# The low half of a block's Gelu values on VectorE: four instructions of 512 columns in place of two of 1024

## The chip, the cores and the metric

The kernel runs on one core of a Trainium2 chip. The metric is the device time of one execution in microseconds (us). TensorE (PE in the profile; PEld is its weight load), VectorE (DVE), ScalarE (ACT), GpSimd (POOL) and SyncE (SP, which here only issues DMAs) each run their own list of instructions in order, and wait for each other through semaphores.

## What is computed

A transformer layer in three parts on `x` of 32 x 256 x 128 (8192 tokens of 128 values): half a mixture-of-experts feed-forward, an attention with 16 heads of 8 values whose scores are formed over the sequence, and the feed-forward again.

```python
x = x + 0.5 * ffn(layernorm(x))     # 8 experts, the best 2 of each token, and a shared one
x = x + attention(layernorm(x))
x = x + 0.5 * ffn(layernorm(x))

def ffn(xf):
    for e in range(8):
        h = gelu(xf @ w1[e] + b1[e])                        # 128 -> 512
        out = out + combine[:, e:e + 1] * (h @ w2[e] + b2[e])   # 512 -> 128
    return out + gelu(xf @ ws1 + bs1) @ ws2 + bs2           # the shared expert
```

## The kernel before

**Precision.** Every product of the feed-forward is made of three bf16 products: a float32 value is split in a high half (bf16) and a low half (what is left, as bf16), and high x high, high x low and low x high are added up. For a Gelu value in `g32` (float32) the high half is read in place, as the upper 16 bits; the low half is `gl = g32 - high`, which VectorE makes. That instruction is what the change touches.

**Blocks.** The feed-forwards run as 120 blocks of 512 token slots each: 32 blocks of the shared expert ("S" in `ORDER`) and 88 of routed tokens ("R"), each of the latter in two units of 256 slots with an expert of their own. `ORDER` writes them out: 8 S, three groups of R (44 blocks), 16 S, three groups of R (44), 8 S. The eight attention passes, one for each chunk of 1024 tokens, run beside the blocks in the middle, from about the 26th to the 86th.

**One block n** goes through these steps (HC = 4 pieces of 128 hidden values, `j`):
- PE `up(n)`, L654 to L656: for each `j` three matmuls of 512 columns (six of 256 in a routed block) into a PSUM bank `hps`.
- ACT `gelus(n)`, L796: for each `j` a Gelu of 128 x 512 (two of 128 x 256 in a routed block) from the bank to `g32[:, n % 2, j]`; it adds one to `gelu_done`.
- DVE `split_block(n)`, L1109: two subtractions of 128 x 1024, each behind two of the block's Gelus; each adds one to `lo_done`.
- PE `down(n)`, L678 to L680: 48 matmuls of 128 columns, 12 for each `j`; before `j` = 0 and `j` = 2 it waits for `lo_done`.
- The result goes out by ACT (`take_y`, L805, routed) or is added to `X` by DVE (`add_shared`, L1064, shared).

**Order on the engines.** It is written by hand, in steps of one block. PE runs `up(n + 2)`, small work, `down(n + 1)`, small work. ACT runs `gelus(n + 2)`, small work, `take_y(n + 1)`, small work. DVE runs `add_shared(n)`, small work, `split_block(n + 2)`, small work. So a block's low halves are made while PE is in `down` of the block before, and are wanted one `up` later. The small work is placed by the tables `START` and `PLANS`, in half steps: layer norm statistics (L890 to L909, which end in `nmr`), the normalising on ACT (L760, `xn`), the turning of `xn` on PE (L582), the gate (L589), the routing (L923 to L970), the group's tables (L992 to L1036), and, in an attention pass, `out` on PE (L631), `att_add` on DVE (L1102, waits for `att_done`) and then `stats1`. In the plan of a pass (`MIDDLE`) `out` is at half step 12 and `att_add` and `stats1` at 13: on DVE they stand right behind a `split_block`.

**GpSimd** issues all scatters of tokens to their slots (L525) and all gathers back (L539, `yg`), 16 DMAs for each chunk, in the order of `SENDS`. The last eight chunks' gathers stand at the end of it; they wait for the stored results of the group that they gather from.

Of the kernel before, what the change touches and what calls it, by code (L numbers as in the profile page):

```python
# [10 lines left out]
ALU = mybir.AluOpType  # L11
# [58 lines left out]
def macaron_block(nc, x, wq, wk, wv, wo, gate_w, gate_b, w1, b1, w2, b2, ws1, bs1, ws2, bs2, out):  # L70
    batch, seq, dim = x.shape
    experts, _, hidden = w1.shape
    HC = hidden // P
# [34 lines left out]
    with ExitStack() as ctx:  # L108
        def sb(name, shape, dt=F32):
            return ctx.enter_context(nc.sbuf_tensor(name, shape, dt))  # L110

        def sem(name):
            return ctx.enter_context(nc.semaphore(name))
# [40 lines left out]
        g32 = sb("g32", [P, 2, HC, BLOCK])  # L154
        gl = sb("gl", [P, 2, HC, BLOCK], BF16)
# [83 lines left out]
        up_done, gelu_done = sem("up_done"), sem("gelu_done")  # L239
        lo_done, down_done = sem("lo_done"), sem("down_done")  # L240
# [55 lines left out]
        def routed(n):  # L296
            return BLOCKS[n][0] == "R"

        def routed_until(n):
            return sum(1 for m in range(n) if routed(m))  # L300

        def shared_until(n):
            return n - routed_until(n)
# [17 lines left out]
        def top_half(values):  # L321
            return values.bitcast(BF16).rearrange("p (n h) -> p n h", h=2)[:, :, 1]

        def top_halves(values):
            return values.bitcast(BF16).rearrange("p j (n h) -> p j n h", h=2)[:, :, :, 1]
# [226 lines left out]
        def _(pe):  # L552
# [87 lines left out]
            def at_expert(weights, e, cols):  # L640
                return weights[:, bass.ds(e, 1), cols].rearrange("p a d -> p (a d)")
# [17 lines left out]
            def down(n, es):  # L659
                g = n % 2  # L660
                bank = yps[g]
                tiles = BT // len(es)
                if n >= 2 and routed(n - 2):
                    pe.wait_ge(y_ready, routed_until(n - 1))
                elif n >= 2:
                    pe.wait_ge(y_added, shared_until(n - 1))
                for h, e in enumerate(es):
                    own = slice(h * tiles, (h + 1) * tiles)
                    pe.matmul(bank[:, own, :].rearrange("p t d -> p (t d)"), at_expert(sel, e, slice(0, P)),  # L669
                              b2rep[:, own, :].rearrange("p t d -> p (t d)"), start=h == 0, stop=False)  # L670
                for j in range(HC):
                    if j % (HC // 2) == 0:
                        pe.wait_ge(lo_done, n * 2 + (1 + j // (HC // 2)))
                    cols = slice(j * P, (j + 1) * P)
                    for t in range(BT):
                        e = es[t // tiles]
                        gh = top_half(g32[:, g, j, t * P:(t + 1) * P])
                        pe.matmul(bank[:, t, :], gh, at_expert(w2h, e, cols), start=False, stop=False)  # L678
                        pe.matmul(bank[:, t, :], gh, at_expert(w2l, e, cols), start=False, stop=False)  # L679
                        last = pe.matmul(bank[:, t, :], gl[:, g, j, t * P:(t + 1) * P], at_expert(w2h, e, cols), start=False,  # L680
                                         stop=j == HC - 1 and t == BT - 1)
                last.then_inc(down_done, 1)
# [39 lines left out]
            for n in range(FIRST_STEP, LAST_STEP):  # L722
                if 0 <= n + 2 < TOTAL:
                    if n + 2 == 0:
                        pe.wait_ge(w_lo, 2)
                        pe.wait_ge(b2_ready, 3)
                        pe.wait_ge(const_ready, 3)
                        pe.wait_ge(wT_sb, 4)
                    if opens_group(n + 2):
                        pe.wait_ge(table_ready, BLOCKS[n + 2][1] + 1)  # L730
                        pe.wait_ge(w_lo, 2 * NX)
                    experts_of[n + 2] = expert_of(n + 2)
                    up(n + 2, experts_of[n + 2])
                parts(2 * n)
                if 0 <= n + 1 < TOTAL:
                    down(n + 1, experts_of[n + 1])
                parts(2 * n + 1)
# [115 lines left out]
        def _(dve):  # L853
            class Order:
                n = 0
# [199 lines left out]
            class Added:  # L1055
                n = 0
# [47 lines left out]

            def split_block(n):
                g = n % 2
                for j in range(0, HC, 2):
                    dve.wait_ge(gelu_done, n * HC + (j + 2))
                    dve.tensor_tensor(gl[:, g, j:j + 2, :], g32[:, g, j:j + 2, :], top_halves(g32[:, g, j:j + 2, :]), ALU.subtract)\  # L1109
                        .then_inc(lo_done, 1)  # L1110

            def parts(h):
                for L, s, at in due(h):
# [41 lines left out]
            for n in range(FIRST_STEP, LAST_STEP):  # L1155
                if 0 <= n < TOTAL and not routed(n):
                    add_shared(n)
                parts(2 * n)
                if 0 <= n + 2 < TOTAL:
                    split_block(n + 2)  # L1160
                parts(2 * n + 1)
# [24 lines left out]
```

## Time and profile before

| | |
|---|---|
| median of 3 runs | 934.0 us (931.93 to 934.83) |
| the profiled execution | 935.53 us |
| its span, first to last instruction | 933.8 us |
| PE busy | 815.9 us, 87% |
| DVE busy | 659.1 us, 71%, of which the two subtractions of a block (240 in all) 289.7 us |
| ACT busy | 547.8 us, 59% |
| PE idle for `gl` | 27.1 us in 8 places |
| mean granted clock of TensorE | 0.949 |

The profile lists for each engine its instructions, the idle time before them and what ended it; a timeline gives them in order of time, with like ones in a row merged. An instruction's duration on DVE or ACT reaches into the next one's: like instructions in a row start at smaller distances than they last. The granted clock of TensorE is given as a share: 1.00 is 2.4 GHz, 0.50 is 1.2 GHz.

### The profile page before, as it was taken

To read this page: it belongs to the slowest core of one execution; us is meant where nothing else is said; L and a number is where in the kernel's file an instruction comes from. 1 tells how busy PE (TensorE), PEld (TensorE's weight loads), DVE (VectorE), ACT (ScalarE), POOL (GpSimd) and SP (SyncE) were. 2 spreads that over 40 slices of the span, in tenths; PEclk is the share of its full clock that TensorE was granted. 3 is DMA by queue.
4 is the path that set the end of the run, shared out by engine and by line. 5 is a ranking of instruction groups with operands and counts; after the bars stand their busy time and mean duration, and the time that the engine had idled before them with its cause. 6 is when DMAs were issued, how large, how long until landed. Compare 5 with 4: busy or idle time off the path is not lost.

```text
span 933.8 us, 28785 instructions
## 1 busy us (share of the span) xinstructions
PE 815.9 (87%) x9547; PEld 722.7 (77%) x9578; DVE 659.1 (71%) x1902; ACT 547.8 (59%) x1256; POOL 568.0 (61%) x543
## 2 busy tenths in 40 slices
PE   2477899999549999999989999997999999999992
PEld 2355689998449898989767778897898899899771
DVE  6885976778156888787588789887866646566674
ACT  3544476785426767667644656665766666666540
POOL 3577707665772377642448774775070777777775
PEclk9967999999869999999999999998999999999996
DMA  7935435576424464634443343553443676689632
GB/s 223 285 103 126 137 75 136 141 163 153 121 60 121 100 146 109 136 93 106 117 92 89 80 123 94 117 123 88 92 113 107 152 152 150 158 188 184 151 106 82
DMA packets 232794, 118.87 MB, mean 127 GB/s; under 512 B 141586, under 2 KB 223313, under 8 KB 232657
## 3 DMA queue, kind: packets, MB, share of 16 engines
q1 hardware_dynamic: 216270, 83.44, 37.2%
q0 software_dynamic: 16384, 33.59, 14.6%
q8 instruction: 88, 1.44, 0.7%
q14 instruction: 52, 0.40, 0.2%
HBM read 25.99 MB, written 59.51 MB: 92 GB/s over the span
## 4 chain that ended last, share of the span: by engine, by line
PE 56%; DVE 18%; issue 8%; POOL 8%; ACT 7%; DMA 2%; SPq 1%; ACTq 0%; POOLq 0%; DVEq 0%
PE yps L678 8%; PE yps L679 7%; PE yps L680 7%; PE hps L655 7%; PE hps L656 7%; PE hps L654 7%; POOL yg L539 4%; PE c L622 3%; POOL slots_in L525 3%; PE c L589 3%; ACT xn L760 3%; DVE gl L1109 3%; ACT g L796 3%; DVE st L890 3%; PE c L582 2%
## 5 line engine op out<-in xcount | busy, mean ns | idle before, releaser
L525 POOL DMA_INDIRECT slots_in<-xhl,idx x256 | 281.7, 1100 | 229.9 <-DVE idx L970 130.9
L796 ACT ACTIVATE g<-hps,b1t 128x256 f32<-128x256 f32 (+1 forms) x832 | 350.0, 519 | 111.8 <-PE hps L656 109.6
L1109 DVE TENSOR_TENSOR gl<-g 128x1024 bf16<-128x1024 f32 x240 | 289.7, 1223 | 156.5 <-ACT g L796 154.5
L678 PE MATMUL yps<-w2h,g 128*128 (+1 forms) x1920 | 337.7, 222 | 27.1 <-DVE gl L1109 27.1
L539 POOL DMA_INDIRECT yg<-slots_out,gix x256 | 277.6, 1084 | 126.7 <-issue 76.8
L679 PE MATMUL yps<-w2l,g 128*128 (+1 forms) x1920 | 337.1, 222 | 0.0
L680 PE MATMUL yps<-w2h,gl 128*128 (+1 forms) x1920 | 337.0, 222 | 0.0
L655 PE MATMUL hps<-xT,w1h 128*128 128x256 bf16 (+1 forms) x832 | 245.6, 295 | 2.3 <-issue 0.7
L656 PE MATMUL hps<-xT,w1l 128*128 128x256 bf16 (+1 forms) x832 | 245.2, 295 | 0.0
L654 PE MATMUL hps<-xT,w1h 128*128 128x256 bf16 (+1 forms) x801 | 233.6, 292 | 4.4 <-issue 2.4
L678 PEld LDWEIGHTS yps<-w2h,g 128*128 128x128 bf16 x1920 | 191.1, 100 | 33.7 <-issue 24.5
L679 PEld LDWEIGHTS yps<-w2l,g 128*128 128x128 bf16 x1920 | 191.3, 100 | 4.6 <-issue 0.3
L680 PEld LDWEIGHTS yps<-w2h,gl 128*128 128x128 bf16 x1920 | 191.1, 100 | 0.0
L805 ACT ACTIVATE yout<-yps 128x512 f32<-128x512 f32 x88 | 52.4, 596 | 157.9 <-PE yps L680 157.9
L654 PEld LDWEIGHTS hps<-xT,w1h 128*128 (+1 forms) x832 | 83.1, 100 | 29.1 <-issue 9.9
L656 PEld LDWEIGHTS hps<-xT,w1l 128*128 (+1 forms) x832 | 82.9, 100 | 26.0 <-issue 3.6
L760 ACT ACTIVATE xn<-X,nmr,rstd 128x128 f32<-128x128 f32 x192 | 76.5, 481 | 43.5 <-DVE nmr L909 35.6
L655 PEld LDWEIGHTS hps<-xT,w1h 128*128 (+1 forms) x832 | 82.8, 100 | 21.0 <-issue 2.8
L1049 DVE SCALAR_TENSOR_TENSOR X<-yg,wts,X 128x128 f32<-128x128 f32 x256 | 70.0, 346 | 35.1 <-DMA yg<-slots_out,gix 33.7
L582 PE MATMUL c<-idf,xn 128*128 128x128 f32 x192 | 30.5, 302 | 35.0 <-ACT xn L760 33.8
L582 PEld LDWEIGHTS c<-idf,xn 128*128 128x128 f32 x192 | 23.4, 153 | 37.1 <-ACT xn L760 20.4
L669 PE MATMUL yps<-b2rep,sel 96*128 96x256 bf16 (+1 forms) x208 | 46.5, 292 | 0.0
(140 smaller groups left out, 666.9 us busy)
## 6 DMA issues: line engine op xcount, KB each, us to landing
slots_out<-yout SPq DMA_DIRECT2D x88, 256.0 KB
slots_in<-xhl SPq DMA_DIRECT2D x16, 512.0 KB, 3.4
slots_in<-zero SPq DMA_DIRECT2D x54, 128.0 KB
X<-in_L_attn_x_dram SPq DMA_DIRECT2D x8, 512.0 KB, 4.5
wst<-in_L_ffn_w_dram SPq DMA_DIRECT2D x16, 256.0 KB, 4.5
slots_in<-xhl,idx POOLq DMA_INDIRECT x256
yg<-slots_out,gix POOLq DMA_INDIRECT x256
out_dram<-X SPq DMA_DIRECT2D x32, 128.0 KB
```

Of the source, the lines that this page charges most:

```text
L525: pool.indirect_dma_start(xbuf[:, :], bass.IndirectOffsetOnAxis(idx[:, f % 2, a:a + 1], 0), xhl[:, f % 2, a % TILES, :], None).then_inc(sc ...
L539: pool.indirect_dma_start(yg[:, k % 2, a, :], None, ybuf[j][:, :], bass.IndirectOffsetOnAxis(gix[:, c, a:a + 1], 0))\
L582: last = pe.transpose(bank[:, t, :], xn[:, n % 2, h * HALF + t, :], idf[:, :])
L654: pe.matmul(bank[:, own], at_expert(w1h, e, cols), xT[:, slot, 0, own], start=True, stop=False)
L655: pe.matmul(bank[:, own], at_expert(w1h, e, cols), xT[:, slot, 1, own], start=False, stop=False)
L656: last = pe.matmul(bank[:, own], at_expert(w1l, e, cols), xT[:, slot, 0, own], start=False, stop=True)
L678: pe.matmul(bank[:, t, :], gh, at_expert(w2h, e, cols), start=False, stop=False)
L679: pe.matmul(bank[:, t, :], gh, at_expert(w2l, e, cols), start=False, stop=False)
L680: last = pe.matmul(bank[:, t, :], gl[:, g, j, t * P:(t + 1) * P], at_expert(w2h, e, cols), start=False, stop=j == HC - 1 and t == BT - 1)
L760: last = act.activation(xn[:, g, t, :], X[:, c * TILES + t, :], ACT.Identity, bias=nmr[:, g, t:t + 1], scale=rstd[:, g, t:t + 1])
L796: last = act.activation(g32[:, n % 2, j, own], hps[j][:, own], ACT.Gelu, bias=b1t[:, bass.ds(e * HC + j, 1)])
L1109: dve.tensor_tensor(gl[:, g, j:j + 2, :], g32[:, g, j:j + 2, :], top_halves(g32[:, g, j:j + 2, :]), ALU.subtract)\
```

## The change

`split_block` makes four subtractions of 128 x 512 instead of two of 128 x 1024. Each waits for one Gelu piece instead of two, and adds one to `lo_done`. `down` waits for `lo_done` before each of its four pieces `j` instead of before `j` = 0 and `j` = 2. The values are the same.

```diff
                 for j in range(HC):
-                    if j % (HC // 2) == 0:
-                        pe.wait_ge(lo_done, n * 2 + (1 + j // (HC // 2)))
+                    pe.wait_ge(lo_done, n * HC + (j + 1))
                     cols = slice(j * P, (j + 1) * P)
...
             def split_block(n):
                 g = n % 2
-                for j in range(0, HC, 2):
-                    dve.wait_ge(gelu_done, n * HC + (j + 2))
-                    dve.tensor_tensor(gl[:, g, j:j + 2, :], g32[:, g, j:j + 2, :], top_halves(g32[:, g, j:j + 2, :]), ALU.subtract)\
-                        .then_inc(lo_done, 1)
+                for j in range(HC):
+                    dve.wait_ge(gelu_done, n * HC + (j + 1))
+                    dve.tensor_tensor(gl[:, g, j, :], g32[:, g, j, :], top_half(g32[:, g, j, :]), ALU.subtract).then_inc(lo_done, 1)
```

On DVE in the first attention pass, where the block's low halves stand ahead of `att_add` (`X<-c`) and the statistics (`st`, `mv`, `ve`), the kernel before has:

```order
L1109 TENSOR_TENSOR gl<-g 128x1024 [waits gelu_done] x2
L1102 TENSOR_TENSOR X<-c,X 128x512 [waits att_done] x2
L890 BN_STATS st<-X 128x6 [waits att_added]
L890 BN_STATS st<-X 128x6 x7
L893 BN_AGGR mv<-st 128x2 [waits dve_order]
L893 BN_AGGR mv<-st 128x2 x7
L895 TENSOR_SCALAR ve<-mv 128x8 [waits dve_order]
```

and the changed kernel, whose line numbers are one lower from here on:

```order
L1108 TENSOR_TENSOR gl<-g 128x512 [waits gelu_done] x4
L1101 TENSOR_TENSOR X<-c,X 128x512 [waits att_done] x2
L889 BN_STATS st<-X 128x6 [waits att_added]
L889 BN_STATS st<-X 128x6 x7
L892 BN_AGGR mv<-st 128x2 [waits dve_order]
L892 BN_AGGR mv<-st 128x2 x7
L894 TENSOR_SCALAR ve<-mv 128x8 [waits dve_order]
```

The last instruction ahead of `att_add` is half as long, and nothing has changed its place.

On PE in `down` of a routed block, at the step from `j` = 0 to `j` = 1 (`yps<-w2h,gl` is the last matmul of `j` = 0), the kernel before has:

```order
L680 MATMUL yps0<-w2h,gl 128x128
L678 REGISTER_ALU
L678 MATMUL yps0<-w2h,g32 128x128
L679 REGISTER_ALU
L679 MATMUL yps0<-w2l,g32 128x128
```

and the changed kernel:

```order
L679 MATMUL yps0<-w2h,gl 128x128
L677 REGISTER_ALU [waits lo_done]
L677 MATMUL yps0<-w2h,g32 128x128
L678 REGISTER_ALU
L678 MATMUL yps0<-w2l,g32 128x128
```

The wait rides on an instruction that was there already; no instruction has moved.

## Rows read from the trace of the kernel before

**Rows 1.** The profile page, busy us (share of span) and instructions of each engine.

```profile
PE 815.9 (87%) x9547; PEld 722.7 (77%) x9578; DVE 659.1 (71%) x1902; ACT 547.8 (59%) x1256; POOL 568.0 (61%) x543
```

**Rows 2.** Page, costliest groups: busy, mean ns | idle before, releaser.

```profile
L1109 DVE TENSOR_TENSOR gl<-g 128x1024 bf16<-128x1024 f32 x240 | 289.7, 1223 | 156.5 <-ACT g L796 154.5
L678 PE MATMUL yps<-w2h,g 128*128 (+1 forms) x1920 | 337.7, 222 | 27.1 <-DVE gl L1109 27.1
```

**Rows 3.** Waits of PE, 277.5 to 744 us: total us, times, longest.

```profile
PE c L582 <- ACT xn L760: 15.0, 8, 2.2
PE c L622 <- DVE prob L1093: 5.2, 1, 5.2
PE yps L678 <- DVE gl L1109: 3.7, 4, 2.2
```

**Rows 4.** Waits of POOL, 744 to 934 us.

```profile
POOL yg L539 <- issue: 38.4, 126, 0.3
POOL yg L539 <- DMA slots_out<-yout: 4.6, 2, 4.3
```

**Rows 5.** Timeline of DVE: start us, us, instruction, count [idle before].

```profile
94.89 0.68 DVE L868 TENSOR_TENSOR w2l<-wst,w2h 128x512 bf16<-128x512 f32 x1
95.49 2.35 DVE L1109 TENSOR_TENSOR gl<-g 128x1024 bf16<-128x1024 f32 x2
97.76 0.15 DVE L980 CAST arow<-asum 128x1 f32<-128x1 bf16 x1
```

**Rows 6.** Timeline of DVE in the second attention pass.

```profile
353.59 1.23 DVE L1109 TENSOR_TENSOR gl<-g 128x1024 bf16<-128x1024 f32 x1 [2.40 <-ACT g L796]
355.05 1.23 DVE L1109 TENSOR_TENSOR gl<-g 128x1024 bf16<-128x1024 f32 x1 [0.23 <-ACT g L796]
356.19 1.28 DVE L1102 TENSOR_TENSOR X<-c,X 128x512 f32<-128x512 f32 x2
...
362.43 0.24 DVE L909 SCALAR_TENSOR_TENSOR nmr<-mv,rstd 128x8 f32<-128x8 f32 x1
```

**Rows 7.** Timeline of ACT: first pass, second (two rows), sixth, eighth.

```profile
316.25 3.19 ACT L760 ACTIVATE xn<-X,nmr,rstd 128x128 f32<-128x128 f32 x8 [0.23 <-DVE nmr L909]
...
362.71 3.19 ACT L760 ACTIVATE xn<-X,nmr,rstd 128x128 f32<-128x128 f32 x8 [0.33 <-DVE nmr L909]
365.80 0.58 ACT L805 ACTIVATE yout<-yps 128x512 f32<-128x512 f32 x1
...
600.01 3.19 ACT L760 ACTIVATE xn<-X,nmr,rstd 128x128 f32<-128x128 f32 x8 [0.66 <-DVE nmr L909]
...
700.68 3.19 ACT L760 ACTIVATE xn<-X,nmr,rstd 128x128 f32<-128x128 f32 x8 [0.24 <-DVE nmr L909]
```

**Rows 8.** Timeline of DVE in the fifth pass, beside shared blocks.

```profile
542.76 1.40 DVE L1049 SCALAR_TENSOR_TENSOR X<-yg,wts,X 128x128 f32<-128x128 f32 x5
544.13 2.52 DVE L1109 TENSOR_TENSOR gl<-g 128x1024 bf16<-128x1024 f32 x2
```

**Rows 9.** Waits of PE for `gl` at 100 to 200, 270 to 280, 510 to 520 us.

```profile
PE yps L678 <- DVE gl L1109: 0.6, 2, 0.4
PE yps L678 <- DVE gl L1109: 9.4, 1, 9.4
PE yps L678 <- DVE gl L1109: 0.6, 1, 0.6
```

**Rows 10.** Timeline of DVE at 256 to 278 us.

```profile
255.91 2.19 DVE L1049 SCALAR_TENSOR_TENSOR X<-yg,wts,X 128x128 f32<-128x128 f32 x8 [18.73 <-DMA yg<-slots_out,gix]
...
275.45 2.38 DVE L1109 TENSOR_TENSOR gl<-g 128x1024 bf16<-128x1024 f32 x2
```

**Rows 11.** Timeline of DVE at 631 to 636 us, ahead of PE's longest wait.

```profile
631.18 2.35 DVE L1109 TENSOR_TENSOR gl<-g 128x1024 bf16<-128x1024 f32 x2
```

**Rows 12.** Stretches: us, busy (instructions) of PE, PEld, DVE, ACT, POOL; clock, DMA.

```profile
319.50:322.90 3.40, 3.40 (x30) 2.99 (x31) 2.91 (x23) 2.33 (x4) 2.58 (x3) 1.00 0.62 156
366.80:370.20 3.40, 3.40 (x19) 2.31 (x18) 2.99 (x22) 1.76 (x4) 2.48 (x4) 0.50 0.46 128
```

## The prediction

> **What bounds the kernel now.** Read the page first: PE is busy 87% of the span, DVE 71%, ACT 59% [rows 1]. So an engine that has time left makes the low halves, and the question is where PE waits for them, at first or second hand. The costliest groups give the first answer: PE stood idle 27.1 us for `gl`, DVE 156.5 us ahead of its own subtractions for Gelus [rows 2]. DVE's 156.5 us say that in many blocks DVE stands ready when a Gelu ends; what follows on DVE then starts one whole subtraction after the block's last Gelu.
>
> Then the stretches. From about 277 us to 744 us PE has hardly another wait than three: 15.0 us in 8 places for ACT's `xn` (one in each attention pass), 5.2 us for the attention's probabilities, 3.7 us in 4 places for `gl` [rows 3]. A wait that is shortened there moves all that comes behind. From 744 us to the end GpSimd is the path: it issues gathers with nothing but 0.3 us between them, 126 times, and waits for stored results only 4.6 us in 2 places [rows 4]. It starts when PE's last block of a group is stored, so all that PE gains before 744 us moves the end, and what it gains later moves nothing. Between 200 and 277 us PE stands idle because DVE stands idle, 18.73 us, for gathered rows [rows 10]; what PE gains before that is kept only as far as it brings the scatters and gathers forward.
>
> **What an instruction costs.** Alone a subtraction of 128 x 1024 lasts 1223 ns [rows 2]; one of 128 x 512 of the same kind (float32 less bf16 to bf16) lasts 0.68 us [rows 5]. In a row they start closer together than they last: the 512 one 0.60 us before its follower (94.89 to 95.49), a pair of 1024 in 2.27 us (95.49 to 97.76), 1.135 each [rows 5]. So where DVE has Gelus waiting, a block takes 4 x 0.60 = 2.41 us in place of 2.27, some 0.14 us more; where DVE waits for the last Gelu, what stands behind starts 1.135 - 0.60 = 0.53 us earlier. Both over 120 blocks: DVE's work grows by some 17 us, under 2% of the span, on an engine with 29% left.
>
> The durations alone say something dearer: 2 x 0.68 - 1.223 = 0.14 us for a pair, 0.28 for a block. This is what the Trainium skill (VectorE: DVE Perf Modes, "The TRN2 errata — SBUF-src ops pay a fixed extra latency per instruction") holds against the change: a fixed latency lies between instructions, one large tile pays it once and small ones each time; by its formula, (N + 151) / 0.96 ns, a pair of 512 is an estimated 157 ns dearer. The trace agrees with the durations, not with the distances in a row; by the page the sum below would come out some 0.4 us worse.
>
> The waits that are added on PE ride on matmuls or register instructions that are there. They cost nothing that the trace shows for the two waits of before; I take zero, and the bound is that each of the 240 new ones could stop PE for one matmul's step, which the order of the pieces hardly allows: a piece of `down` keeps PE longer than the 0.60 us in which DVE makes the next one (the matmuls of L678, which lie all through `down`, fill 337.7 us [rows 2]: over 120 blocks of four pieces 0.70 us each). Nothing is queued behind a longer wait, since a piece is ready earlier or 0.14 us later than in the pair.
>
> **Part 1, the attention passes.** Behind the block's last Gelu follow on DVE: `gl` 1.23 us, `att_add`, statistics, `nmr`; then ACT's `xn` starts, then PE's turning, for which PE waits [rows 6, 3]. With the last piece half as long `att_add` starts 0.53 us earlier, at 355.66 in place of 356.19; in the timeline PE's `out` is over by then. `nmr` comes 0.53 us earlier too. But ACT is late next: it has just ended the Gelus of another block, and stood idle for `nmr` only 0.33 us in the second pass, 0.23 in the first, 0.24 in the eighth [rows 7]. Instructions on ACT overlap by 0.10 us (`xn` ends at 365.90, the next starts at 365.80 [rows 7]), so a pass gains its idle time and 0.10, at most 0.53. For the seven passes beside routed blocks (seven such idle times, from the first pass's 0.23 to the eighth's 0.24; six of them, all but the sixth pass's 0.66, come to 1.53) that is 1.53 + 6 x 0.10 + 0.53 = **2.66 us**. The fifth pass gains nothing: DVE comes late to the block's Gelus, at 544.13 behind a combine [rows 8], and four pieces from there end when the pair did.
>
> **Part 2, PE's own waits for `gl`.** Where DVE is late with a block, PE starts with the first piece, 0.60 us after DVE's start instead of 1.135, so each wait loses up to 0.53 us. The 9.4 us wait at 277 us ends with DVE's pair at 275.45 [rows 9, 10] and gives 0.53. (The one before it, behind the 18.73 us, gives none: the next wait eats it.) Of the four after 277 us the one of 2.2 gives 0.53; the one of 0.6 some 0.4, since DVE has worked through one more block ahead of it; the other two, 0.9 together, 0.7. Before 200 us there are two, 0.6 together [rows 9]; DVE works through block after block there and is some 0.4 us later itself: 0.2. Sum **2.4 us**.
>
> **Part 3, what gets longer.** PE's wait of 5.2 us [rows 3] hangs on a pair that DVE works through without a wait at 631.18, ahead of the softmax [rows 11]: **0.14 us** more. In some 40 of the 120 blocks DVE has all four Gelus waiting and ends 0.14 us later; elsewhere PE wants these halves later than that, and I count nothing.
>
> **Part 4, the clock.** After PE's wait in a pass the granted clock fell to 0.50 (1.2 GHz) in four of the eight passes, for 3.4 us, as at 366.80; in the others, as at 319.50, it stayed at 1.00 (2.4 GHz). PE got through 19 matmuls in such a stretch and 30 at full clock [rows 12]. A fall costs 11/30 of 3.4, 1.25 us, at least, and 1.7 at most; I take 1.5. The waits ahead get 0.3 to 0.5 us shorter, from about 1.9 to about 1.5 us. That can take away none to four of these falls, or, since waits of one length were followed by both, add some: from +3 to -6 us. I take one fall less, **1.5 us**, the low side, since no row shows at what length it stops.
>
> **The sum.** 2.66 + 2.4 - 0.14 + 1.5 = 6.4 us. The profiled execution took 935.53 us, with a span of 933.8; it would take 929.1. The median of the runs is 1.5 us below it, so I forecast 934.0 - 6.4 = **927.6 us**.
>
> **The rivals.**
> - *The clock goes with the waits.* All four falls vanish: 4 x 1.5 instead of 1.5, 934.0 - 4.9 - 6.0 = 923.1 us. For it: the pass with the shortest wait shows no fall. Against: the one with the longest shows none either. 0.18.
> - *The gain is eaten.* ACT's idle ahead of `xn` is all that a pass has (0.33, 0.23, 0.24 [rows 7]), and any small delay of the Gelus, or one fall of the clock more, takes it; only Part 2 stays: 934.0 - 2.4 + 0.14 + 1.5 = some 933 us. For it: the gains are small pieces, and ACT's work stands right ahead of each. Against: nothing in Part 1 counts more than ACT's own idle time. 0.22.
> - *DVE becomes the path* (slower). The distance of 0.60 us is read from instructions that do not wait for ACT. If a piece with a wait of its own takes much longer to start, DVE falls behind the Gelus, which come every 0.73 us in a routed block (its two subtractions, each behind two pieces of Gelu, start at 353.59 and 355.05 [rows 6]). From a distance of 0.85 us on (four pieces, 3.4 us, less three Gelus, 2.2 us, against 1.23 now) the last piece ends later than today, and every pass pays. At 1.1 us a pass pays 4.4 - 2.2 - 1.23, about 1.0 us, seven times, and the pair of Part 3 twice that: 934.0 + 9 - 2 = 941 us. Against it: DVE starts right behind the Gelu that it waited for, and the wait is one that the pair has too. 0.08.
> - That fewer instructions change than said is excluded by the order: four pieces stand in each place of two, and nothing else has moved.
>
> **How the numbers follow.** The forecast's own case (924.5 to 931) has 0.52, the others 0.18, 0.22 and 0.08. Faster by over 0.3%, 2.8 us, which is about what a measurement of this kernel can tell from no change, means below 931.2: 0.52 + 0.18 = 0.70. Within it: 0.22. Slower, above 936.8: 0.08. The range leaves out the lower part of the first rival and the slower one: 922.5 to 933.5.
>
> **What would show it.** Subtractions of 128 x 512 x480, 0.69 us each and 0.60 apart in a row; DVE busy some 675 us. PE's waits for `xn` in the passes 12 to 13 us instead of 15.0, and ACT's idle ahead of `xn` near zero in seven of them: Part 1. PE's waits for `gl` after 277 us at 1.5 to 2 us instead of 3.7: Part 2. Fewer stretches at 0.50: Part 4. Wrong would be: `xn` starting when it did, PE's new waits with idle time of their own at the second to fourth piece, or GpSimd waiting for anything but the first stored results after 744 us, since then the end is set elsewhere.

## The result and the profile after

The changed kernel takes 919.3 us (median of 4 runs, 915.84 to 921.79); the kernel before, run beside it, 933.8 us (931.93 to 934.83). The ratio is 0.9845, with a 95% interval of 0.9809 to 0.9881: **14.4 us faster**. The direction was forecast, the size was not: 927.6 us and a range from 922.5 us up were too slow by 8.3 and 3.2 us. The profiled execution after took 921.79 us (span 920.1), 13.7 us less than the one before.

The page after, busy time of each engine and the groups that answer to [rows 1, 2] (busy, mean ns | idle before, releaser):

```profile
PE 812.6 (88%) x9547; PEld 721.7 (78%) x9578; DVE 686.2 (75%) x2142; ACT 545.9 (59%) x1256; POOL 540.4 (59%) x543
...
L525 POOL DMA_INDIRECT slots_in<-xhl,idx x256 | 265.4, 1037 | 242.9 <-DVE idx L969 136.1
L1108 DVE TENSOR_TENSOR gl<-g 128x512 bf16<-128x512 f32 x480 | 316.2, 691 | 110.8 <-ACT g L795 104.5
L677 PE MATMUL yps<-w2h,g 128*128 (+1 forms) x1920 | 339.7, 223 | 25.0 <-DVE gl L1108 24.9
L539 POOL DMA_INDIRECT yg<-slots_out,gix x256 | 266.3, 1040 | 127.5 <-issue 76.5
```

Compare with [rows 1]: DVE has 27.1 us more work, and GpSimd, whose instructions nobody touched, has 27.6 us **less** (568.0 to 540.4). PE's idle time for `gl` fell by only 2.2 us. So most of the gain is not in the wait that the change shortens at first hand. Of GpSimd's 27.6 us, 16.3 are the scatters' (L525; 281.7 us before) and 11.3 the gathers' (L539; 277.6 before); below, only what lies behind 740 us, where GpSimd sets the end, is counted as time gained.

PE's waits from 279 to 736 us, for [rows 3] (total us, times, longest):

```profile
PE c L582 <- ACT xn L759: 11.4, 8, 1.5
PE c L622 <- DVE prob L1092: 5.5, 1, 5.5
PE yps L677 <- DVE gl L1108: 2.3, 3, 1.8
```

The stretches behind the second, third, fourth and eighth pass, each 4.5 us from the start of PE's turning (columns as in [rows 12], the granted clock is the number after POOL's; 0.62 is 3.4 us at 0.50 and the rest at 1.00). Before:

```profile
365.95:370.45 4.50, 4.50 (x26) 3.39 (x27) 3.94 (x26) 2.86 (x6) 3.28 (x5) 0.62 0.37 102
413.91:418.41 4.50, 4.50 (x26) 3.56 (x27) 3.95 (x26) 2.86 (x6) 0.00 (x0) 0.62 0.20 62
461.89:466.39 4.50, 4.28 (x16) 2.49 (x18) 1.23 (x1) 3.41 (x6) 0.00 (x0) 0.62 0.38 113
703.92:708.42 4.50, 4.50 (x26) 3.46 (x27) 1.23 (x1) 3.73 (x8) 0.00 (x0) 0.62 0.38 113
```

and after:

```profile
366.38:370.88 4.50, 4.50 (x42) 4.15 (x42) 3.94 (x26) 3.04 (x6) 3.33 (x4) 1.00 0.58 141
412.26:416.76 4.50, 4.50 (x42) 4.07 (x42) 3.95 (x26) 3.06 (x6) 0.00 (x0) 1.00 0.20 62
458.15:462.65 4.50, 4.44 (x29) 3.16 (x30) 2.76 (x4) 4.50 (x8) 0.00 (x0) 1.00 0.37 112
696.63:701.13 4.50, 4.50 (x42) 4.15 (x42) 2.53 (x3) 4.50 (x11) 0.00 (x0) 1.00 0.50 141
```

All four falls to 0.50 (1.2 GHz) behind a pass are gone, not one. And the last eight chunks' gathers, before and then after (POOL's group over the stretch: busy, mean ns | idle before, releasers):

```profile
L539 POOL DMA_INDIRECT yg<-slots_out,gix x128 | 138.8, 1085 | 43.0 <-issue 38.4 <-DMA slots_out<-yout 4.6
```
```profile
L539 POOL DMA_INDIRECT yg<-slots_out,gix x128 | 133.3, 1042 | 44.9 <-issue 38.1 <-DMA slots_out<-yout 6.8
```

The same 128 gathers are issued in 5.5 us less. Where the 13.7 us lie, from both traces (a pass's gain is how much earlier the block behind it starts on PE, less the shorter wait):

| | us |
|---|---|
| up to some 290 us: falls of the clock at 98 and 184 us that the profile before does not have (the one at 78 us is 3.4 us shorter), less small gains | +1.3 |
| PE's waits for `xn`, 15.0 to 11.4 | -3.6 |
| four falls behind the passes, about 1.65 each | -6.6 |
| PE's waits for `gl`, 3.7 to 2.3 | -1.4 |
| PE's wait for the probabilities, 5.17 to 5.47 | +0.3 |
| these five | -10.0 |
| seen: first gather of the last eight chunks at 740.41 instead of 748.75 us | -8.3 |
| from there to the last gather's end, 177.5 to 172.0 us | -5.5 |
| the span | -13.7 |

Between the -10.0 and the -8.3 stand small differences of other blocks that I did not follow.

### The profile page after: what moved, and what is told of

Read it like the earlier page. It is cut to its first block, busy times and chain, and to the rows that moved or that the text cites. A ratio compares the mean times of both kernels' runs of the same rounds, so it can differ in the third digit from the quotient of the medians.

```text
span 920.1 us, 29025 instructions
## 1 busy us (share of the span) xinstructions
PE 812.6 (88%) x9547; PEld 721.7 (78%) x9578; DVE 686.2 (75%) x2142; ACT 545.9 (59%) x1256; POOL 540.4 (59%) x543
## 4 chain that ended last, share of the span: by engine, by line
PE 64%; DVE 12%; POOL 8%; ACT 8%; issue 7%; DMA 1%; ACTq 0%; POOLq 0%; DVEq 0%
PE yps L677 9%; PE yps L678 9%; PE yps L679 9%; PE hps L655 8%; PE hps L654 8%; PE hps L656 8%; POOL yg L539 4%; ACT xn L759 4%; POOL slots_in L525 4%; PE c L589 3%; PE c L622 3%; DVE gl L1108 3%; ACT g L795 2%; PE yps L669 2%; PE c L582 2%
## 5 line engine op out<-in xcount | busy, mean ns | idle before, releaser
L525 POOL DMA_INDIRECT slots_in<-xhl,idx x256 | 265.4, 1037 | 242.9 <-DVE idx L969 136.1
L1108 DVE TENSOR_TENSOR gl<-g 128x512 bf16<-128x512 f32 x480 | 316.2, 691 | 110.8 <-ACT g L795 104.5
L539 POOL DMA_INDIRECT yg<-slots_out,gix x256 | 266.3, 1040 | 127.5 <-issue 76.5
L589 PEld LDWEIGHTS c<-gw,xnT 128*128 128x128 f32 x256 | 36.5, 226 | 12.6 <-ACT xnT L771 10.9
```

Source lines behind the costliest of these rows:

```text
L525: pool.indirect_dma_start(xbuf[:, :], bass.IndirectOffsetOnAxis(idx[:, f % 2, a:a + 1], 0), xhl[:, f % 2, a % TILES, :], None).then_inc(sc ...
L539: pool.indirect_dma_start(yg[:, k % 2, a, :], None, ybuf[j][:, :], bass.IndirectOffsetOnAxis(gix[:, c, a:a + 1], 0))\
L1108: dve.tensor_tensor(gl[:, g, j, :], g32[:, g, j, :], top_half(g32[:, g, j, :]), ALU.subtract).then_inc(lo_done, 1)
```

## The experiments

Three claims had to be told apart: that the gain ahead of 740 us comes through the eight blocks in front of `att_add` alone; that the clock fell because of PE's idle time there; and that GpSimd's issues got shorter because of the length of DVE's subtractions, not because of when they start. All but e9 are built from one kernel that cuts a block's subtraction by a table (`one`: 2048 columns, `two`: 1024, `four`: 512, `eight`: 256, each behind the Gelu that ends its piece; `late`: four, in pairs behind two Gelus), and PE waits ahead of each piece. `two` everywhere is the kernel before, `four` everywhere the changed one. The kernel before took 934.6 us beside e1 to e4, and 933.3 beside the others. A gain in us that is named for a run is its ratio applied to these, which can differ from the difference of the medians by 1 us or so.

**e1: four pieces only in the eight blocks ahead of `att_add`.**

```diff
+        def mode(n):
+            return "four" if n in (32, 38, 44, 50, 64, 70, 76, 82) else "two"
```

> Four pieces only in the 8 blocks whose low halves stand right ahead of att_add (one in each attention pass); two pieces in the other 112. Theory W (PE's waits in the passes and the clock that falls after them): the waits for xn drop from 15.0 to some 11.5 us and the four stretches at 0.50 behind them mostly go, so 8 blocks of 120 give 3.5 us and up to 6.6 us: 924 to 930 us. Rival G (GpSimd issues its gathers faster because DVE's instructions are shorter) makes nothing of it in 8 blocks: the gathers after 740 us take as long as before (177.5 us from the first to the end of the last), and the kernel stays at 934 if W is wrong.

Measured 926.7 us, ratio 0.9929 (0.9904 to 0.9955). PE's waits there:

```profile
PE c L600 <- ACT xn L779: 12.1, 8, 1.8
...
PE yps L697 <- DVE gl L1129: 3.7, 4, 2.2
```

No fall behind any pass; the block behind each of the four passes starts 2.11 to 2.22 us earlier against its predecessor, as in the changed kernel. The waits for `gl` stay at 3.7 and the gathers at 177.8 us. Eight of 120 blocks bring nearly half of the gain: 6.6 us.

**e2: four pieces in the last 32 blocks only, none earlier than in the pair.** Each waits for both Gelus of its pair, so that only the length differs.

```diff
+        def mode(n):
+            return "late" if n >= 88 else "two"
```

> Four pieces only in the last 32 blocks (88 to 119), and each piece there still waits for both Gelus of its pair, as in the kernel before: shorter instructions that start no earlier. Theory G (a gather's issue on GpSimd is held up while a subtraction of DVE runs, and a shorter one holds it less): the gathers' stretch shrinks from 177.5 to some 172 us, 934 - 5 = 929 us, and the long issues of about 1.9 us go. Rival W (all of the gain comes from earlier starts ahead of PE): 934 us, the stretch stays at 177.5 us, since PE is not the path there.

Measured 929.0 us, ratio 0.9933 (0.9913 to 0.9954). The gathers took 172.0 us. The group of their issues:

```profile
L557 POOL DMA_INDIRECT yg<-slots_out,gix x128 | 131.9, 1031 | 44.1 <-issue 38.4 <-DMA slots_out<-yout 5.7
```

The length of DVE's instructions does it, not their start. e1 and e2 together (6.6 and 6.3 us) leave 1.6 of the 14.5 that the changed kernel's ratio gives, about the 1.4 us of PE's waits for `gl`; each of these gains has an interval of some 2 us to either side.

**e3: one piece of 2048 columns in the last 32 blocks.**

```diff
+        def mode(n):
+            return "one" if n >= 88 else "two"
```

> One subtraction of 128x2048 in each of the last 32 blocks (88 to 119), two pieces elsewhere. Theory G: issues are held up to twice as long, the gathers' stretch grows by some 5 us or more, 938 to 942 us. Rival W: PE wants these halves over 4 us later than they are made, so nothing changes: 934 us.

Measured 963.2 us, ratio 1.0298 (1.0252 to 1.0343), far more than expected. The gathers took 206.4 us:

```profile
L557 POOL DMA_INDIRECT yg<-slots_out,gix x128 | 167.7, 1310 | 42.5 <-issue 37.5 <-DMA slots_out<-yout 4.7 <-DVEq L1072 0.3
```

How an issue is held stands in the timelines. In the kernel before, two issues on POOL and the two subtractions on DVE (start, duration, instruction):

```profile
774.96 1.27 POOL L539 DMA_INDIRECT yg<-slots_out,gix  x1 [0.30 <-issue]
776.54 1.15 POOL L539 DMA_INDIRECT yg<-slots_out,gix  x1 [0.30 <-issue]
```
```profile
774.19 1.22 DVE L1109 TENSOR_TENSOR gl<-g 128x1024 bf16<-128x1024 f32 x1 [2.85 <-ACT g L796]
775.65 1.23 DVE L1109 TENSOR_TENSOR gl<-g 128x1024 bf16<-128x1024 f32 x1 [0.23 <-ACT g L796]
```

and in e3, one of each:

```profile
774.82 2.73 POOL L557 DMA_INDIRECT yg<-slots_out,gix  x1 [0.30 <-issue]
```
```profile
774.43 2.29 DVE L1129 TENSOR_TENSOR gl<-g 128x2048 bf16<-128x2048 f32 x1 [3.24 <-ACT g L815]
```

The first issue before starts inside a subtraction that ends at 775.41 and itself ends at 776.23, 0.82 us later; the second ends 0.81 us behind the other one's end; in e3 the subtraction ends at 776.72 and the issue at 777.55, 0.83 later. This holds for all 44 issues over 1.05 us that start inside a subtraction in the kernel before (0.80 to 0.84 us) and for all 30 in e3 (0.81 to 0.86). An issue that starts elsewhere lasts 0.95 to 0.96 us on average, and in the kernel before so do the seven that start in the last 0.12 us of a subtraction (0.94 to 0.95 us). So what is held lies, by an estimate from these rows, some 0.13 us into an issue (0.95 less 0.82). In e3 each of the 30 subtractions holds one issue, for 2.47 us instead of 0.95: 30 x 1.52 = 46 us. Before, 59 issues start inside a subtraction and last 1.226 us on average, after the change 58 and 1.138: 59 x 0.276 = 16 us and 58 x 0.188 = 11 us. The differences, 30 and 5, are the 29 and 5.5 us by which the stretches differ.

The Trainium skill states such a rule (SBUF — State Buffer, "SBUF: two separate sides"): VectorE and GpSimd share a pair of SBUF ports, which a VectorE instruction with two SBUF inputs takes for its whole length against a GpSimd instruction that reads SBUF; whichever starts first has them, and the other waits fully. The trace agrees for the issues; that it is their reading of the index table `gix`, which lies in SBUF, that waits was not tested. Of a subtraction that waits for an issue it shows nothing: in the kernel before 56 of the 60 behind 745 us start inside an issue, and last 1225 ns like the other four. The same section says of a DMA that it measured that it was blocked until about 115 ns behind the end of VectorE's instruction. Here the issue ends 0.82 us behind it, and the measurement decides.

**e5: as e2, but one operand of these subtractions lies in PSUM** (bank `c0`; their low halves are therefore not those of the Gelus).

```diff
+                        high = c0[:, ta:tb, :].rearrange("p t d -> p (t d)") if n >= 88 else top_half(g32[:, g, ja, own])
+                        dve.tensor_tensor(gl[:, g, ja, own], g32[:, g, ja, own], high, ALU.subtract)\
```

> As the run of late pieces in the last 32 blocks, but there the second operand of the subtraction is read from a PSUM bank that is not in use (c0) instead of g32's high half in SBUF; the low halves of these 32 blocks are therefore not the Gelu's. Theory P (what holds a gather's issue is an instruction of DVE that reads two operands from SBUF): the gathers' stretch falls well below the 172.0 us of the late pieces, to 128 issues of 0.95 to 1.0 us and as many gaps of 0.3, some 162 to 165 us, so 920 us. Rival (any subtraction of that length holds it, or its write does): 172 us again and 929 us.

The issue's time fell to its floor. The group over the stretch, and two issues beside two such pairs:

```profile
L557 POOL DMA_INDIRECT yg<-slots_out,gix x128 | 121.7, 951 | 53.5 <-issue 40.4 <-DMA slots_out<-yout 13.2
```
```profile
773.56 0.94 POOL L557 DMA_INDIRECT yg<-slots_out,gix  x1 [0.30 <-issue]
774.81 0.94 POOL L557 DMA_INDIRECT yg<-slots_out,gix  x1 [0.30 <-issue]
```
```profile
773.12 1.29 DVE L1134 TENSOR_TENSOR gl<-g,c 128x512 bf16<-128x512 f32 x2 [2.80 <-ACT g L815]
774.58 1.29 DVE L1134 TENSOR_TENSOR gl<-g,c 128x512 bf16<-128x512 f32 x2 [0.17 <-ACT g L815]
```

DVE is as busy as in e2 (684 and 689 ns a piece), and both issues start inside its work and are not held. So a subtraction holds GpSimd when both its operands lie in SBUF; its length, its start and its write, which are as in e2, do not do it without that. The time was 925.0 us, ratio 0.991 (0.9877 to 0.9943), not the 920 expected: GpSimd now runs ahead of PE and waits 13.2 us for stored results instead of 4.6, 6.7 us of it at 877 us. The stretch took 170.2 us, not the 162 to 165 expected. PE's last blocks are the next limit.

**e6, e11: four pieces, and eight in the last 32 blocks; e12: eight everywhere.**

```diff
+        def mode(n):
+            return "eight" if n >= 88 else "four"
```

> The changed kernel with eight pieces of 128x256 in the last 32 blocks (88 to 119), four elsewhere. If the hold is as long as what is left of DVE's instruction, half the length holds half as long: the gathers' stretch goes from 172.0 to some 169 us, 919 - 3 = 916 us. If a short instruction that starts again and again holds as much as a long one (there is one of them half of the time either way), 172 us and 919 us.

> Eight pieces of 256 in the last 32 blocks, four of 512 elsewhere, once more: the gathers' stretch 169 us against 172 us of the changed kernel, so 2 to 3 us less than it: 916 to 917 us.

> Eight pieces of 256 in every block. If the distance of a piece of 256 is some 0.33 us, eight take 2.7 us in place of 2.4 where DVE works through a block, 0.3 us more; what stands behind a block's last Gelu starts up to 0.27 us earlier, but in the passes ACT has no idle time left to give (xn follows the Gelus at once), so nothing is gained there, and DVE, some 36 us busier, costs PE some of its waits back: 916 to 920 us, no faster than eight pieces in the last 32 blocks alone.

e6 took 916.2 us (ratio 0.9833, 0.9791 to 0.9874), e11, the same kernel again, 917.0 (0.9829, 0.979 to 0.9868), e12 920.8 (0.9846, 0.9801 to 0.9892). The changed kernel beside e11 and e12 (**e10**) took 917.7 (0.9848, 0.9811 to 0.9885).

> The changed kernel once more (four pieces of 512 in every block), for the comparison with pieces of 256 on one chip: 919 us.

The gathers in e6, e11, e12, whose stretches took 169.1, 171.7 and 171.2 us (172.1 and 171.9 in the changed kernel's two profiles):

```profile
L557 POOL DMA_INDIRECT yg<-slots_out,gix x128 | 130.4, 1018 | 45.9 <-issue 37.5 <-DMA slots_out<-yout 8.4
```
```profile
L557 POOL DMA_INDIRECT yg<-slots_out,gix x128 | 131.5, 1028 | 46.7 <-issue 38.1 <-DMA slots_out<-yout 8.6
```
```profile
L557 POOL DMA_INDIRECT yg<-slots_out,gix x128 | 129.8, 1014 | 46.7 <-issue 38.1 <-DMA slots_out<-yout 8.6
```

The 128 issues get 2 to 3.5 us shorter in all (133.3 in the changed kernel). The stretch of 169 us that was expected came in e6; in e11, the same kernel, and in e12 GpSimd gave most of the gain back waiting for results (8.6 us instead of 6.8). By the intervals pieces of 256 columns are not measurably better than 512; no version measurably beats the changed kernel.

**e4: the kernel before, with 24 small matmuls on PE inside its wait of each pass.** They write what nobody reads.

```diff
+            def keep_busy(t):
+                pe.wait_ge(att_added, t * 2 + 2)
+                bank_free()
+                for k in range(24):
+                    pe.matmul(c0[:, k % HALF, :], onesb[:, :], upper[:, :], start=True, stop=True)
```

> The kernel before (two pieces everywhere), with 24 matmuls of 128 columns more on PE in each of the 8 attention passes, in its wait for xn, into a bank that the turning overwrites: some 1.3 us of work in waits of 1.4 to 2.2 us. It adds work and takes none away. Theory C (the clock falls because PE stood idle in the wait): the stretches at 0.50 behind the passes go from four to none or one, 934 - 6 = 928 us. Rival (the falls come from what follows, the float32 turning, or from chance): four falls as before, 934 us or a little more.

Measured 931.3 us, ratio 0.997 (0.9948 to 0.9992): faster with work added. Its wait, and two stretches that stood at 0.50 before:

```profile
PE c L606 <- ACT xn L787: 4.6, 7, 0.9
```
```profile
366.80:370.20 3.40, 3.40 (x31) 3.05 (x32) 2.92 (x22) 2.27 (x4) 2.49 (x4) 1.00 0.48 134
414.60:418.00 3.40, 3.40 (x34) 3.19 (x31) 3.02 (x14) 1.77 (x5) 0.00 (x0) 1.00 0.24 73
```

The block behind each of the four passes starts earlier by 1.60, 1.59, 1.67 and 1.46 us, 6.3 us together, and the one behind the other four by nothing: that is what a fall costs, with no work taken away. Of it 5.0 us are left at the last block of the second group (0.7 and 0.4 were lost at 267 and 647 us), and 4.8 in the profiled execution's time; by the ratio it is 2.8 (0.7 to 4.9), perhaps less since the kernel before often has fewer than four falls (below).

**e7: the changed kernel, with a copy of 128 x 384 on ACT ahead of `xn` in the passes.** It puts back the time that `xn` gained and leaves the four pieces.

```diff
+                        if L >= 2:
+                            act.wait_ge(att_added, t_ * 2 + 2)
+                            act.activation(spare[:, :], idle[:, :], ACT.Copy)
                         normalise(chunk_of(L, s), n1, f if L >= 2 else f - 1)
```

> The changed kernel (four pieces) with one copy of 128x384 more on ACT ahead of xn in each of the 8 attention passes: it puts back some 0.5 us of PE's wait for xn, and nothing else. Theory C (the clock falls when that wait is long): the waits go from 11.4 back to some 15 us, and one to five of the eight passes end in a stretch at 0.50 again: 919 + 4 + 1.6 for each, 925 to 930 us. Rival (the falls went for another reason): 923 us and none.

Measured 924.3 us, ratio 0.9901 (0.9865 to 0.9937), 5 to 7 us above the changed kernel and just below the 925 to 930 expected.

```profile
PE c L603 <- ACT xn L782: 14.5, 8, 1.9
```
```profile
364.80:368.20 3.40, 3.40 (x18) 2.41 (x17) 3.02 (x15) 2.39 (x6) 2.49 (x4) 0.50 0.49 123
412.60:416.00 3.40, 3.40 (x19) 2.45 (x17) 2.99 (x17) 2.37 (x5) 0.00 (x0) 0.50 0.28 82
460.40:463.80 3.40, 3.40 (x12) 1.68 (x11) 1.71 (x2) 2.45 (x4) 0.00 (x0) 0.50 0.36 107
```

With the waits three of the falls came back; the gathers stayed short (170.7 us).

**e8: four pieces in the first 88 blocks without the eight of e1.**

```diff
+        def mode(n):
+            return "four" if n < 88 and n not in (32, 38, 44, 50, 64, 70, 76, 82) else "two"
```

> Four pieces in the blocks 0 to 87 but for the 8 blocks ahead of att_add, two there and in the last 32: the changed kernel without its two large parts. Theory W and G: the waits for xn stay at 15.0 us with falls of the clock behind some passes, the gathers' stretch stays at 177.5 us; what is left are PE's waits for gl, 1 to 2 us: 932 to 934 us. If much of the gain lies elsewhere: below 930 us.

Measured 929.8 us, ratio 0.9968 (0.9946 to 0.9989), lower than expected, and just below the 930 that was to say that much of the gain lies elsewhere. By the ratio the gain is 3.0 us (1.0 to 5.0), so the 1 to 2 us expected are not excluded.

```profile
PE c L600 <- ACT xn L779: 15.3, 8, 2.2
...
PE yps L697 <- DVE gl L1133: 2.6, 3, 1.8
```

The waits for `xn` are as long as before, those for `gl` are short, the gathers take 176.7 us, all as expected; but this profile has one fall behind a pass, not four. So I counted them in all profiles, pass by pass. In the six with long waits (before, e2, e3, e5, e7, e8) the seven passes beside routed blocks wait 1.75 to 2.32 us, and 4, 3, 4, 3, 3 and 1 of them are followed by a fall: 18 of 42. Waits of 1.31 to 1.77 us (all passes of after, e1, e6 and e9 to e12, and the fifth pass of those six) are followed by none in 62, and the eight passes of e4 by none. PE's wait for `gl` near 480 us, outside the passes, shows the same: in the seven profiles in which it lasts 2.2 to 2.4 us (before, e1 to e5, e9) a fall follows in four (e1, e2, e5, e9), in the seven in which it lasts 1.6 to 1.9 us in none. The shorter wait ends the falls. Of the longer ones some bring a fall, and not always in the same passes; what decides that I did not find. Whether four pieces outside the eight blocks make falls rarer, as this one profile has it, is not shown.

**e9: the changed kernel, with PE's waits in pairs again.**

```diff
-                    pe.wait_ge(lo_done, n * HC + (j + 1))
+                    if j % 2 == 0:
+                        pe.wait_ge(lo_done, n * HC + (j + 2))
```

> The changed kernel, but PE waits for its pieces in pairs as before (ahead of j = 0 for the first two, ahead of j = 2 for all four): VectorE's half of the change alone. What the earlier start of PE is worth: PE's waits for gl after 277 us go from 2.3 us up to some 4 us, and the one at 277 us grows by 0.5: 919 + 2 = 921 us. The waits for xn and the gathers stay as in the changed kernel. If more than 3 us are lost, the earlier start does more than these waits show.

Measured 921.0 us (919.6 to 923.55), ratio 0.9874 (0.9837 to 0.9912), some 3 us above e10 beside it (916.83 to 920.65), with intervals that overlap. PE's waits for `gl` after 279 us:

```profile
PE yps L678 <- DVE gl L1109: 4.3, 4, 2.4
```

4.3 us instead of the 2.0 to 2.3 of the changed kernel: PE's start on the first piece is worth about 2 us, and the two waits that it adds to a block cost nothing that can be seen. This profile also has a fall of the clock behind its wait of 2.4 us, which e10's, with 1.8 us there, has not.

## Why the prediction was right or wrong

- **What an instruction costs: right.** Four in a row, with no wait:

```profile
623.74 2.54 DVE L1108 TENSOR_TENSOR gl<-g 128x512 bf16<-128x512 f32 x4
```

  They start (2.54 - 0.69) / 3 = 0.62 us apart; over all such rows the median is 0.60, and one lasts 691 ns. The rival in which DVE becomes the path did not come: also behind its own Gelu a piece starts at once. DVE's busy time grew by 27 us instead of 17, since the busy time counts durations and not distances.
- **Part 1: right in its mechanism, too small.** 3.6 us instead of 2.66. The limit was the one named, ACT's idle time, and the rival in which the gain is eaten did not come: the wait got shorter in all eight passes. In the second pass, DVE and then ACT:

```profile
353.78 2.88 DVE L1108 TENSOR_TENSOR gl<-g 128x512 bf16<-128x512 f32 x4 [2.30 <-ACT g L795]
356.57 1.28 DVE L1101 TENSOR_TENSOR X<-c,X 128x512 f32<-128x512 f32 x2
```
```profile
360.26 3.03 ACT L795 ACTIVATE g<-hps,b1t 128x256 f32<-128x256 f32 x8 [0.26 <-PE hps L656]
363.12 3.20 ACT L759 ACTIVATE xn<-X,nmr,rstd 128x128 f32<-128x128 f32 x8
```

  `xn` now starts behind the last Gelu with no idle time, where [rows 7] had 0.33. The fifth pass, for which nothing was counted, gave 0.11; the sixth 0.77 (2.19 to 1.42), more than the 0.53 taken as the most. The other six gave 2.68 together instead of 2.13; why a pass gives more than its idle time and 0.10 is not shown.
- **Part 2: right.** After 277 us PE's waits for `gl` fell by 1.4 us (1.6 forecast); the two before 200 us, 0.6 together, are gone in this profile (e10's, of the same kernel, has one of 0.7); the 9.4 us wait lost 0.2 instead of 0.53. Some 2.2 us instead of 2.4.
- **Part 3: right in sign,** 0.3 us instead of 0.14.
- **Part 4: the term that was too small.** I took one fall of four, 1.5 us, "since no row shows at what length it stops". All four went, 6.6 us, inside the bounds given (+3 to -6) but for 0.6. The rival in which the clock goes with the waits was the one that came true, though its 923.1 us lacks what GpSimd gained; e1, e4 and e7 show that the falls hang on PE's idle time. What spoke against it, that the longest wait had no fall, was no evidence: a long wait is followed by a fall in only 18 of 42 cases, a short one in none of 62.
- **The step that failed** is in the first part: "From 744 us to the end GpSimd is the path", and "what it gains later moves nothing". The first is right; that PE's gains there move nothing was tested by no run alone. But GpSimd's pace was taken as a constant, and what DVE's shorter instructions do to it stood in the sum at nothing. The 128 issues lasted 1.085 us on average and the unheld ones 0.95, and the difference stood in the timeline of POOL beside that of DVE, which I had not laid side by side. What DVE did after 744 us moved the end by 5.5 us (e2 alone: 6.3, 4.3 to 8.1 by its ratio). That VectorE can hold an issue was weighed nowhere, though 44 issues over 1.05 us in the trace of the kernel before show it.
- **The start:** +1.3 us, not foreseen: two falls of the clock ahead of 200 us in this profile that the one before has not. In e10's, the same kernel, neither is there, its first pass is 4.4 us earlier, and its execution took 916.83 us. So much is spread between executions of one kernel.

With four falls instead of one and the gathers' 5.5 us the forecast's own sum would have been 6.4 + (6.6 - 1.5) + 5.5 = 17.0 us, against 13.7 in the profiled executions; the start's 1.3 and the 1.7 between PE's gains and the first gather make up most of the difference.

## What to carry to other kernels

Where the last engine on the path is GpSimd with indirect DMAs to issue, lay its timeline beside VectorE's: here a VectorE subtraction with both inputs in SBUF stopped an issue that fell into it until it ended, so its length, and not only its total, was a cost. Cutting it gave 5.5 us that no wait shows, and with one input in PSUM the issues were not held at all. A wait of TensorE has two prices, its own length and the clock behind it; where some waits are followed by a fall and others not, price the case in which all of them stop. The Trainium skill (Perfetto Trace Analysis, "Optimizing Scalar/DVE Operations") says that breaking up instructions may help where VectorE is not saturated but causes bubbles elsewhere. The runs agree, with 14.4 us from twice the instructions; pieces of 256 columns brought nothing measurable beyond those of 512.

## What was not expected of the hardware

- GpSimd's issue of an indirect DMA that starts inside a two-operand SBUF subtraction of DVE ends 0.82 us (0.80 to 0.84, 44 cases) behind that subtraction's end. The mean over 128 issues was 1310 ns beside 2048 columns, 1078 to 1086 beside 1024, 1031 to 1043 beside 512, 1014 to 1028 beside 256, and 951 with one operand in PSUM.
- 24 useless matmuls in a wait of TensorE made the kernel 2.8 us faster (0.7 to 4.9), since the stretch behind stayed at a granted clock of 1.00.
- A fall of the clock behind a pass costs 1.5 to 1.7 us and lasts 3.4. Waits of 1.31 to 1.77 us brought none in 62 passes, those of 1.75 to 2.32 us 18 in 42.
